# Residual tokens gathered from GpSimd's queue instead of one SyncE DMA

## What was changed

The one DMA of SyncE (`load_tokens`) goes. In its place GpSimd issues eight indirect DMAs, one for each batch and half of 128 tokens. Each reads 128 row numbers from a new tile `token_rows`, one to a partition, made by one iota at the start, and fetches one row of 512 bytes for each. They stand in pairs among the masks of batch 1, between its first and its eighth mask. Each has a semaphore of its own, and each residual sum waits for the two of its batch.

```diff
 POOL_ORDER
-    mask_group:0:11 wide_lo:0:5 split_rope:3:0 mask_group:1:0 mask_group:1:1 mask_group:1:2 mask_group:1:3
-    mask_group:1:4 mask_group:1:5 mask_group:1:6 mask_group:1:7 mask_group:1:8 mask_group:1:9 mask_group:1:10
+    mask_group:0:11 wide_lo:0:5 split_rope:3:0 mask_group:1:0 gather_tokens:0:0 gather_tokens:0:1 mask_group:1:1 mask_group:1:2 gather_tokens:1:0 gather_tokens:1:1 mask_group:1:3
+    mask_group:1:4 gather_tokens:2:0 gather_tokens:2:1 mask_group:1:5 mask_group:1:6 gather_tokens:3:0 gather_tokens:3:1 mask_group:1:7 mask_group:1:8 mask_group:1:9 mask_group:1:10
 SP_ORDER
-    stack_max:0:0 load_wide:0:3 stack_max:0:1 load_wide:0:4 stack_heads:2:1 load_wide:0:5 load_tokens:0:0
+    stack_max:0:0 load_wide:0:3 stack_max:0:1 load_wide:0:4 stack_heads:2:1 load_wide:0:5
...
+        token_rows = sb("token_rows", [P, NB * NT], I32)
...
-        ld_tokens = sem("ld_tokens")
+        ld_tokens = [sem(f"ld_tokens{at}") for at in range(NB * NT)]
...
-        x_tiles = x.rearrange("b (t p) d -> p b t d", p=P)
+        x_rows = x.rearrange("b t d -> (b t) d")
...
-            def load_tokens(n, j):
-                sp.dma_start(tokens[:, :, :, :], x_tiles).then_inc(ld_tokens, 16)
...
-            pool.wait_ge(pool_consts, 5)
+            pool.iota(token_rows[:, :], pattern=[[P, NB * NT]], base=0, channel_multiplier=1).then_inc(pool_consts, 1)
+            pool.wait_ge(pool_consts, 6)
+
+            def gather_tokens(n, t):
+                at = n * NT + t
+                pool.indirect_dma_start(tokens[:, n, t, :], None, x_rows,
+                                        bass.IndirectOffsetOnAxis(ap=token_rows[:, at:at + 1].bitcast(U32), axis=0)
+                                        ).then_inc(ld_tokens[at], 16)
...
             def residual(n, j):
-                if n == 0:
-                    dve.wait_ge(ld_tokens, 16)
+                for t in range(NT):
+                    dve.wait_ge(ld_tokens[n * NT + t], 16)
                 dve.wait_ge(pe_o, n + 1)
```

More of the change, by code:

```diff
@@ L537, in _ @@
             run(SP_ORDER, {
-                "load_wide": load_wide, "load_tokens": load_tokens, "stack_max": stack_max, "store": store,
+                "load_wide": load_wide, "stack_max": stack_max, "store": store,
                 **stack_steps(sp),
@@ L887, in _ @@
             run(POOL_ORDER, {
-                "clear_values": clear_values, "mask_group": mask_group, "deviation1": deviation1,
+                "clear_values": clear_values, "gather_tokens": gather_tokens, "mask_group": mask_group, "deviation1": deviation1,
                 "deviation2": deviation2, **shared_steps(pool, pool_shared), **stack_steps(pool),
```

## What the kernel has to compute

```python
def attention(x):                       # x: (32, 256, 128)
    c_kv = x @ W_kv_down
    k_rope = rotary(c_kv @ W_k_rope); q_rope = rotary(x @ W_q_rope)
    k, v, q = c_kv @ W_k_up, c_kv @ W_v_up, x @ W_q        # 16 heads of 8
    scores = (einsum('bqhd,bkhd->bhqk', q, k) + einsum('bqr,bkr->bqk', q_rope, k_rope)[:, None]) / sqrt(8 + 32)
    return (softmax(where(causal, -inf, scores)) @ v) @ W_o
def ffn(x):
    probs = softmax(x @ Wg); top 2 of 8 experts, weights renormalised -> cw
    return gelu(x @ W1) @ W2 + sum_e cw[e] * (gelu(x @ Wu[e]) @ Wd[e])
x = layernorm(x + attention(x))         # the residual uses the tokens that the change fetches in another way
x = layernorm(x + ffn(x))
```

## Where the time went without the edit

| what | value |
|---|---|
| time, median of 3 runs | 159.3 us (158.39 to 159.54) |
| the profiled execution, span of its slowest core | 158.7 us |
| spans of the eight cores | 153.0 to 158.7 us |
| busy: TensorE, VectorE, ScalarE, GpSimd | 127.4, 119.0, 90.0, 88.8 us |
| GpSimd busy between 58 and 68 us, and between 68 and 80 us | 7.37 and 1.91 us |
| TensorE busy between 58 and 68 us, and between 68 and 80 us | 7.77 and 11.33 us |
| all 48 masks: on GpSimd, mean of one | 25.2 us, 541 ns |
| the tokens' DMA: size, issue to landing | 512 KB, 9.3 us |
| first use of the tokens on VectorE (first residual sum) | 83.0 us |

### One profiled run, no edit

The page is one execution under the profiler, slowest core; times in us unless marked ns, Lnnn a source line. Parts: engine busy times, 40 slices in busy tenths (PEclk is TensorE's granted clock), DMA queues, the critical chain, the costliest instruction groups (busy, mean ns, idle before and its releaser), DMA issues.

```text
span 158.7 us, 3908 instructions; the slowest of 8 cores (153.0 to 158.7 us)
## 1 busy us (share of the span) xinstructions
PE 127.4 (80%) x1480; PEld 93.0 (59%) x1480; DVE 119.0 (75%) x315; ACT 90.0 (57%) x184; POOL 88.8 (56%) x122
## 2 busy tenths in 40 slices
PE   6859968068885999569999999999996999869910
PEld 4426754024352368253776686899975978769910
DVE  4565867099999199194796774899989989988882
ACT  3336241122875147711588899787894799825400
POOL 8144964004797097701278863288786718697901
PEclk9996899857999699955999999999999999999997
DMA  5842959603497015200000000000001000010101
GB/s 114 179 133 65 108 106 102 103 7 105 126 105 170 4 30 77 28 0 4 0 4 4 0 4 0 4 2 6 0 4 33 0 4 0 0 39 0 32 5 33
DMA packets 7566, 6.92 MB, mean 44 GB/s; under 512 B 668, under 2 KB 6652, under 8 KB 7548
## 3 DMA queue, kind: packets, MB, share of 16 engines
q1 hardware_dynamic: 7404, 6.61, 22.7%
q10 hardware_dynamic: 144, 0.07, 0.3%
HBM read 4.12 MB, written 0.52 MB: 29 GB/s over the span
## 4 chain that ended last, share of the span: by engine, by line
PE 30%; DVE 24%; DMA 14%; POOL 14%; issue 11%; SPq 2%; ACT 2%; POOLq 0%; DVEq 0%
PE banks L550 10%; DMA rope_rows<-roped_lo 9%; DVE tokens L1091 8%; PE avbank L659 6%; DMA xT_in<-x_turned 5%; POOL probs L873 4%; PE banks L640 4%; PE banks L616 3%; POOL wide_lo L408 3%; PE banks L613 3%; POOL hid_lo L442 2%; DVE tokens L1017 2%; DVE tokens L1112 2%; DVE stacks L941 2%; POOL roped_hi L429 2%
## 5 line engine op out<-in xcount | busy, mean ns | idle before, releaser
L442 POOL TENSOR_TENSOR hid_lo<-wide_in,hid_hi 128x512 f16<-128x512 f32 x29 | 33.3, 1173 | 13.4 <-ACT wide_in L834 13.4
L873 POOL TENSOR_SCALAR_AFFINE_SELECT probs<-probs 128x256 f32<-128x256 f32 (+1 forms) x48 | 25.2, 541 | 18.8 <-ACT probs L802 17.9
L949 DVE TENSOR_REDUCE neg_max<-banks 128x2 f32<-128x512 f32 (+1 forms) x48 | 30.4, 683 | 6.2 <-PE banks L616 6.1
L802 ACT ACTIVATE probs<-banks 128x512 f32<-128x512 f32 x48 | 25.8, 608 | 11.0 <-PE banks L640 10.9
L833 ACT ACTIVATE hid_hi<-banks 128x512 f16<-128x512 f32 x36 | 22.9, 637 | 9.2 <-PE banks L550 9.2
L613 PE MATMUL banks<-causal,ident_bf 128*128 128x256 bf16 (+1 forms) x48 | 16.8, 351 | 13.0 <-DVE neg_max L949 8.0
L550 PE MATMUL banks<-wide_hi,hid_hi 128*128 128x128 f16 x144 | 25.3, 220 | 2.4 <-DVE tokens L1091 2.4
L550 PE MATMUL banks<-wide_hi,hid_lo 128*128 128x128 f16 x144 | 25.2, 219 | 0.0
L550 PE MATMUL banks<-wide_lo,hid_hi 128*128 128x128 f16 x144 | 25.2, 219 | 0.0
L834 ACT ACTIVATE wide_in<-banks 128x512 f32<-128x512 f32 x36 | 23.3, 646 | 0.0
L1091 DVE SCALAR_TENSOR_TENSOR tokens<-banks,gates,tokens 128x128 f32<-128x128 f32 x64 | 19.4, 344 | 2.6 <-DVE tokens L1091 0.5
(11 more groups left out here) (134 smaller groups left out, 266.8 us busy)
## 6 DMA issues: line engine op xcount, KB each, us to landing
wide_in<-w_up SPq DMA_DIRECT2D x3, 384.0 KB, 8.4
wide_in<-w_down SPq DMA_DIRECT2D x3, 384.0 KB, 4.7
stacks<-qk SPq DMA_DIRECT2D x8, 128.0 KB
stacks<-qk SPq DMA_DIRECT2D x8, 64.0 KB
tokens<-x SPq DMA_DIRECT2D x1, 512.0 KB, 9.3
out<-tokens SPq DMA_DIRECT2D x4, 128.0 KB, 2.0
xT_in<-x_turned SPq DMA_DIRECT2D x1, 384.0 KB, 7.9
rope<-rope_tables SPq DMA_DIRECT2D x1, 256.0 KB, 5.8
```

The costliest lines, as they stand in the source:

```text
L442: engine.tensor_tensor(hid[LO][:, e, :], hid_full[:, e, :], hid[HI][:, e, :], ALU.subtract).then_inc(semaphores["split_hidden"], 1)
L802: act.activation(probs[:, g, :], bank_of["score_group", n, g], ACT.Exp, scale=SCORE_SCALE).then_inc(act_exp, 1)
L873: pool.affine_select(out=block_of, in_=block_of, compare_op=ALU.is_ge, fill=0.0, base=0, pattern=[[0, heads], [1, P]], channel_multiplier= ...
L949: dve.tensor_reduce(maxima(n)[:, t, piece, HI, first:first + nh], bank_of["max_group", n, g].rearrange("p (h k) -> p h k", h=nh), AX_X, AL ...
```

## Timing with the edit

The kernel now needs 4.0% more time.

The change made the kernel slower: 165.48 us (164.86 to 167.36, 4 runs) against 158.84 us (158.32 to 159.54, 4 runs) before, a ratio of 1.0405 with a 95% interval of 1.0355 to 1.0455. The profiled execution's slowest core, core 7, has a span of 163.7 us; the eight cores lie between 159.6 and 163.7 us.

A forecast was written before the change was run, and what follows sets the result against it. It took TensorE as held by batch 3's rope rows until 68.67 us, then full. Late mask 1.5 plus transfers 0.5 made about 2 us: 159.3 + 2 = 161.3 us, range 158.8 to 165.0 us.

The forecast's parts named there:

- slower, and by this way: Batch 1's masking: GpSimd's eighth mask ends late and delays TensorE's value step; about 2 us slower, chance of over 1% 0.58.
- the size of the issues: GpSimd's queue among batch 1's masks: eight added gather issues at an estimated 1.0 us each make 8 us.
- 1.5 us of delay: TensorE's value step needing batch 1's eighth mask: mask ends near 73.2 us, step started near 71.7 us before.
- from there on TensorE is full: TensorE from 68.67 us on, after its wait for the rope rows: no idle time, so little is won back.
- the early value steps: Value steps before the eighth mask's: their delay falls into TensorE's wait for batch 3's rope rows anyway; no size given.
- the transfers: First 256 KB of gathers run beside batch 3's rope copies: 1 us more, partly overlapping the late mask, counted as 0.5.

## Review

### Why the time came out as it did, and where the prediction went wrong

**Main cause, shown.** The change puts eight short DMA issues into GpSimd's queue among the masks of batch 1. Together with their gaps they held GpSimd for 10.8 us, and the masks behind them came late: TensorE's value step for the eighth mask started at 76.04 us instead of 71.32 us (slowest core of each kernel). Take as "the stage" what lies between GpSimd's start on the low part of batch 3's rope rows, the landmark, and TensorE's transposition of batch 1's value products. With the one SyncE load left as it was and eight useless subtractions of about the same length at those places, the stage took 24.6 us, against 25.0 with the gathers and 18.3 before (medians of eight cores), and the kernel 164.45 us against 160.01 us. With all 512 KB issued once from GpSimd at the place of the first gather it took 158.14 us, against the same 160.01 us.

**Right: slower, and by this way.** The prediction said that one of GpSimd's masks would be late and TensorE's value step with it. It gave 161.3 us, and 165.0 us as the upper end; measured were 165.48 us. The loss forecast was 2.0 us (159.3 to 161.3), the measured one 6.6 us (158.84 to 165.48).

**Wrong: the size of the issues.** The prediction took 1.0 us for an issue, called an estimate, so 8 us for eight. One gather alone holds GpSimd 0.94 us, the first one 1.16, but ahead of each lie 0.16 to 0.27 us more, so that a pair takes 2.3 us. And the fifth took 2.18 us, since it ran into VectorE's copies of the rope rows. These are a row of GpSimd's timeline and one of VectorE's, core 7 after:

```profile
68.84 2.18 POOL L859 DMA_INDIRECT tokens<-x,token_rows  x1 [0.16 <-issue]
```

```profile
68.19 2.71 DVE L946 COPY stacks<-rope_rows 96x4096 f16<-96x4096 f16 x2 [4.10 <-DMA rope_rows<-roped_lo]
```

Eight cost 10.8 us. The eighth mask ended at 76.0 us, not at 73.2 us. The prediction also put the value step that needs it at 71.7 us in the kernel before, where it started at 71.32 us. Its 1.5 us of delay were in truth 4.7 us on the clock of the trace, of which 0.3 us are core 7's later arrival at the landmark; counted from the landmark they are 4.4 us (15.47 against 11.04).

**Missing: TensorE's clock behind the late value step.** The prediction had no such term; it only said that from there on TensorE is full. It is full, but not at one speed. From the value step to the end of the stage the same matmuls took 9.60 us on the slowest core after and 8.65 us on the slowest before, 9.3 against 8.3 us in the median of the cores. The windows of core 7 after show the clock (columns: the stretch and its length in us; busy us and instructions of TensorE, its weight loads, VectorE, ScalarE and GpSimd; granted TensorE clock; DMA share; GB/s):

```profile
61.00:66.00 5.00, 2.74 (x28) 1.80 (x25) 3.05 (x9) 2.61 (x5) 4.00 (x7) 0.88 0.68 71
66.00:71.00 5.00, 4.90 (x35) 2.29 (x32) 2.81 (x3) 2.19 (x5) 4.57 (x5) 0.50 0.20 39
71.00:77.00 6.00, 2.86 (x30) 1.34 (x28) 1.48 (x4) 1.34 (x3) 5.28 (x10) 0.78 0.16 44
77.00:82.00 5.00, 5.00 (x38) 2.51 (x35) 1.79 (x4) 0.96 (x2) 0.90 (x2) 0.51 0.01 3
```

Twice TensorE was idle for about half of a stretch (2.74 of 5 us, 2.86 of 6 us busy), and twice it then worked almost without a gap at 0.50 and 0.51 of its clock, that is at 1.2 instead of 2.4 GHz. Before there was one such stretch on that kernel's slowest core, core 2:

```profile
66.00:70.00 4.00, 1.33 (x7) 0.80 (x8) 2.84 (x5) 0.97 (x2) 1.22 (x3) 0.76 0.00 0
70.00:74.00 4.00, 4.00 (x33) 2.32 (x31) 1.65 (x3) 0.96 (x2) 0.63 (x1) 0.50 0.00 0
```

Only the second of the two, behind the late mask, cost time. The first fell into time that TensorE would have spent waiting for the mask. On four cores of the kernel after, TensorE was busy for 7.1 to 7.3 us ahead of the value step, on the others for 8.6 to 10.0 us, and on all eight it started that step 15.5 to 15.7 us behind the landmark. This is the part of the stage ahead of it on core 2 after, at a mean granted clock of 0.92:

```profile
58.59:74.22 15.63, 7.12 (x84) 4.56 (x82) 7.70 (x16) 6.20 (x12) 13.32 (x19) 0.92 0.34 50
```

So of the slowest cores' 5.4 us in the stage, 4.4 are the late mask and 1.0 the lower clock behind it.

**Partly right: the early value steps.** The prediction let them fall into TensorE's wait for the rope rows. With the first four gathers alone, the rest loaded by SyncE, that is what happened on the slowest core: TensorE waited 3.2 us for masks and no longer for the rope rows, and the kernel took 159.73 us against 160.01 us, ratio 1.0005. But the slack was not the whole reason. The value step for the eighth mask was 1.4 us late even so, and the rest of the stage was 1.3 us shorter than before, because TensorE had its full clock there on every core. With the last four alone it was 163.13 us against 159.27 us. The value step came only 0.3 us later than with the first four, but the rest of the stage took 9.1 us and not 7.0, at the lower clock for a part of it. How much of that is the place of the gathers, and how much the one among them that the rope copies lengthened, stays open.

**Right in size, small in effect: the transfers.** The prediction took 1 us more for the rope rows' copies beside the gathers' transfers. With 512 KB moved at that time in one issue these copies took 6.17 us against 5.35 us, and the stage was 0.9 us longer, while the whole time was not longer at all. In the changed kernel the value step waited for its mask on every core, long after the rope rows were there, so this term hid behind the other.

**Open.** With the same eight gathers at other places (three ahead of the rounding of batch 3's rope rows, five around the eleventh mask of batch 1) the stage was back at 18.9 us, but the time was 162.40 us against 160.01 us. Waits of 0.92 and 1.88 us ahead of two late value steps of the batch are part of it; what the rest is was not isolated.

### What to carry to other kernels

Count what a DMA costs the engine that issues it, with the gaps between, and by issues, not by bytes: here one issue of 512 KB from GpSimd held it for 1.05 us and eight of 64 KB for 10.8 us. Slack in an in-order queue is what is left at each place, not its sum over a stage. When TensorE is made to wait, look at the granted clock as well, but ask where the slower stretch lies: ahead of a wait that ends late anyway it cost nothing here, and behind the last wait the same matmuls took 1.0 us longer. Two placements that let TensorE go on at nearly the same moment (12.05 and 12.36 us behind the landmark) still differed by 2 us in what followed, for that reason.

### What the runs showed of the hardware that was not expected

A gather on GpSimd that overlaps VectorE's f16 copies took 2.18 us instead of 0.94 us, and ended 0.12 us behind them (71.02 and 70.90 us); on all eight cores it took 2.18 us. Not only DMA issues are lengthened: of the useless subtractions the pair beside the copies took 3.23 us instead of 2.27 us. In the kernel before, three masks on core 1 took 2.43 us where the copies began 0.95 us behind their start, and 1.39 us on core 2, where the copies began 1.07 us behind it and the third mask was already under way. These are a row of GpSimd's timeline and one of VectorE's, core 1 before:

```profile
61.93 2.43 POOL L873 TENSOR_SCALAR_AFFINE_SELECT probs<-probs 128x256 f32<-128x256 f32 x3 [0.65 <-ACT probs L802]
```

```profile
62.88 2.56 DVE L941 COPY stacks<-rope_rows 96x4096 f16<-96x4096 f16 x2 [3.21 <-DMA rope_rows<-roped_lo]
```

The Trainium skill, page SBUF — State Buffer, section Who interferes with whom, says that VectorE in its 2-port modes and GpSimd take one shared port pair in turns, and that the one that comes second is blocked for the whole of the other's instruction. By that rule, the end of the gather right behind the copies agrees (0.12 us). That these copies ran in such a mode no run here shows. And with the gathers at other places, one that began 0.17 us ahead of the copies on core 0 took 1.51 us all the same, so the order of the two starts doesn't settle everything.
